# Reordering the row gathers and the weight splits at the entry of the second layer

## The chip, the cores and the metric

One Trainium2 chip, one core. The metric is the device time of one execution in microseconds. All times in the traces are counted from the start of the profiled execution's span. The engines are TensorE (PE), VectorE (DVE), ScalarE (ACT), GpSimd (POOL) and SyncE (SP); SP only issues transfers here, and POOL issues the gathers.

## The reference

Two pre-norm layers over an input of 8 sequences of 256 tokens with 256 features (2048 rows). Each layer adds an attention and then a feed-forward part to the residual stream.

```python
x = x + L0_attn(layernorm(x))   # linear attention with decay, 16 heads of 16
x = x + L0_ffn(layernorm(x))    # 64 experts, 8 per token, capacity 512 rows each
x = x + L1_attn(layernorm(x))   # linear attention with decay, 16 heads of 128, gated
x = x + L1_ffn(layernorm(x))    # silu(x Wg) * (x Wu), then Wd; hidden width 1024
```

In the expert part each token's eight results are weighted and summed:

```python
y_pair = y[e_sorted, safe_pos] * (s_sorted * valid)[:, None]
out = zeros.at[tok_sorted].add(y_pair)
```

In the second layer's attention, q, k, v come from one projection with SiLU, scores are multiplied by a decay table, the heads' outputs are normalized by their mean square, gated by a sigmoid and projected back.

## The kernel before, in words

Matrix products that matter are done in three fp32r passes: each operand is split into a high part (ACT, a copy that rounds) and a low part (DVE, the difference), and PE adds high x high, high x low and low x high.

**Experts.** 64 experts are worked through in a software pipeline. Each result, 512 rows of 256, is stored by SP to `y_rows` in HBM (`store_expert`), which counts `b_stored`.

**Passage to the second layer.** A sequence `q` has two row tiles of 128 tokens. For each of its eight choices `k` (ordered by expert number), POOL gathers the rows from `y_rows` with two indirect transfers, one per row tile (`gather_rows(q, k)`), and DVE adds them with their weights into the residual `X` (`d_combine(q, k)`, two instructions at L1847). `gather_stored` first waits until expert 56 + k is stored, the last that the k-th choice can come from. In this document "tile 0" and "tile 1" are sequences 0 and 1, which make up the first turn; "a pair" is the two gathers of one `(q, k)`. Once tile 0 has its eight choices, DVE takes its statistics, POOL the reciprocal root (`rsqrt`, L599), DVE normalizes, PE transposes (`d_trans3`, L729), ACT and DVE split the result. PE is kept busy with 15 idle products (`keep_warm`) from the time that tile 0's choice 6 is added, and then with 6 more. After seven groups of value products PE transposes tile 1. The order of the additions of the first two sequences is written out by hand in `FIRST_COMBINED`.

**Second layer.** Four turns of two sequences (512 rows). A turn has value products over four weight units V0 to V3 (L983), then 16 heads. In head `h` PE does the scores, the query of head h+1 (L992 for its four high matmuls and L996 for the two with the low weights), key and gate products, the attention (L1044), and the output projection of head h-1. DVE masks the scores, makes low parts (L1606) and applies the gate at L1954, once a head. Turn 0's last head also does the first value products of turn 1, which need V0.

**Weight units.** The weights stand in units: V0 to V3, H0 to H15 (one per head; H(i) also carries 256 words of the output projection of head i-2), O, and in later turns F0 to F7. `ring` has 5 slots for split units. In turn 0 each unit is split once: SP loads its raw words into one of two buffers `raw`, ACT writes the high part (`high_part`, L1317, L1318), DVE the low part (`low_split`, L1606 and L1787). SP then stores the split unit to `wsplit` in HBM for later turns, and loads raw words for the unit two further on. SP does this in the order of the list `UNITS`, turn 0's units, then turn 1's V0 to V3:

```python
def move_unit(n):
    m = split_number(n)
    if m is None:
        load_unit(n)
        return
    store_unit(m)
    if m + 2 < len(SPLITS) and n >= SLOTS:
        load_raw(m + 2)
```

`store_unit` (L508) waits for the unit's low part, `load_raw` is L500, `load_unit` (L518) brings a split unit back into the ring. V0 to V3, H0, H1 and H2 are split before head 0. In the heads of turn 0 ACT does its high part at the start of a head, DVE its low part near the head's end, just ahead of an addition for a later sequence and the gate. The units per head before: H3 at head 0, H4 and H5 at head 1, H6 at head 2, and so on to O at head 12.

Of the kernel before, what the change touches and what calls it, by code (L numbers as in the profile page):

```python
# [24 lines left out]
E, TOPK, FE = 64, 8, 96  # L25
CAP = 2 * T * TOPK // E
CT = CAP // P
H1, HD1 = 16, 128
# [16 lines left out]
SLOTS = 5  # L45
# [67 lines left out]
def build(nc, x, consts, ids, w0, b0qk, b0v, w0out, b0out, slopes0, gatew, moe_in, moe_down,  # L113
          slopes1, w1, norm1, identity, out,
          xhat_rows, slot_ids, y_rows):
    with ExitStack() as ctx:
# [200 lines left out]
        def gather_step(q, k):  # L317

            return 2 * k + q if q < 2 else q * TOPK + k

        FIRST_COMBINED = ([(0, k) for k in range(5)] + [(1, 0), (0, 5), (1, 1), (0, 6), (1, 2), (0, 7)]
                          + [(1, k) for k in range(3, TOPK)])

        def combined(q, k):

            return TB * (FIRST_COMBINED.index((q, k)) + 1) if q < 2 else q * COMB_STEPS + TB * (k + 1)

# [19 lines left out]
        PLACE = {u: n for n, u in enumerate(UNITS)}  # L347
# [254 lines left out]
        def _(pool):  # L602
# [63 lines left out]
            def gather_rows(q, k):  # L666

                after(pool, "d_comb_steps", combined_before(gather_step(q, k)))
                pool.sem_inc(S["pool_carrier"], 1)
                for t in range(TB):  # L670
                    c = column(t, k)
                    pool.indirect_dma_start(  # L672
                        gathered(gather_step(q, k), t), None, y_rows,
                        bass.IndirectOffsetOnAxis(ap=SLOT[:, q, c:c + 1].bitcast(U32), axis=0),
                        bounds_check=E * CAP - 1, oob_is_err=False).then_inc(d_row[q % 2][k], 16)

            def gather_stored(q, k):
                top_expert = E - TOPK + k
                pool.wait_ge(b_stored[0], 16 * (top_expert // 2 + 1))
                pool.wait_ge(b_stored[1], 16 * ((top_expert + 1) // 2))  # L680
                pool.sem_inc(S["pool_carrier"], 1)
                gather_rows(q, k)
# [2 lines left out]
                load_rows(e, e % 2)  # L685
            gather_stored(0, 0)
            load_rows(E - 1, 1)
            for k in range(TOPK - 1):
                gather_stored(1, k)
                gather_stored(0, k + 1)  # L690
            rsqrt(pool, "d_var3", "d_rstd3", var[:], rstd[:], 1)
            gather_rows(1, TOPK - 1)
            rsqrt(pool, "d_var3", "d_rstd3", var[:], rstd[:], 2)

            def dturn(b, ahead, back):
# [491 lines left out]
        def _(act):  # L1187
# [117 lines left out]
            def high_part(n):  # L1305

                m = split_number(n)
                kind, i = UNITS[n][1:]
                act.wait_ge(raw_loaded[m % 2], raw_count(m))
                slot_free(act, n)  # L1310
                src = raw[:, m % 2, :]
                if kind == "O":
                    for j in range(2):
                        ins = nc.scalar.activation(high(n)[:, j * D:(j + 1) * D], src[:, j * D:(j + 1) * D],
                                                   ACT.Copy, scale=nrmh[:, H1 - 2 + j:H1 - 1 + j])
                elif kind == "H" and i >= 2:
                    nc.scalar.activation(high(n)[:, 0:HW], src[:, 0:HW], ACT.Copy)  # L1317
                    ins = nc.scalar.activation(high(n)[:, HW:], src[:, HW:], ACT.Copy, scale=nrmh[:, i - 2:i - 1])  # L1318
                else:
                    words = unit_words(kind, i)  # L1320
                    ins = nc.scalar.activation(high(n)[:, 0:words], src[:, 0:words], ACT.Copy)
                ins.then_inc(S["d_whi"], 1)
# [160 lines left out]
            def dturn(b, back, ffn):  # L1483
                d_front(b, back)
                if ffn:
                    for j in range(HJ):
                        d_hidden(b - 1, j)
                ahead = b + 1 < NP
                if b == 0:
                    high_part(PLACE[0, "H", 2])  # L1490
                d_query(b, 0)
                d_key(b, 0)
                d_value(b, 0)
                d_gates(b, 0)
                for h in range(H1):
                    if b == 0 and h == 0:
                        high_part(PLACE[0, "H", 3])
                    if b == 0 and h == 1:
                        high_part(PLACE[0, "H", 4])
                    if b == 0 and 0 < h <= H1 - SLOTS + 1:  # L1500
                        high_part(PLACE[b, "H", h - 1] + SLOTS)
                    if h > 0:
                        d_high_gated(b, h - 1)
                    d_masked(b, h, 0)
                    if h + 1 < H1:
                        d_query(b, h + 1)
                    elif ahead:
                        d_high3(b + 1, 1)
                    d_masked(b, h, 1)
                    if h + 1 < H1:  # L1510
                        d_key(b, h + 1)
                        d_value(b, h + 1)
                        d_gates(b, h + 1)
                    elif ahead:
                        d_evict(b + 1, 0)
                    if ahead and h + 1 == H1 - 1:
                        d_high3(b + 1, 0)
                    d_square(b, h)
                d_high_gated(b, H1 - 1)
# [17 lines left out]
        def _(dve):  # L1537
# [351 lines left out]
            b_result(E - 1, 1)  # L1889
            for q, k in FIRST_COMBINED[E - COMBINE_FROM:]:  # L1890
                if (q, k) == (0, TOPK - 1):
# [122 lines left out]
            def dturn(b, back, ffn):  # L2014
                ahead = b + 1 < NP
                if b == 0:
                    low_split(PLACE[0, "H", 1])
                    for n in range(EARLY):
                        d_combine(2, n)
                    low_split(PLACE[0, "H", 2])  # L2020
                if back:
                    d_mean_square(b - 1)
                    d_residual(b - 1)
                    d_norm4(b - 1)
                    if b == 1:
                        low_split(PLACE[1, "F", 0])
                    d_low4(b - 1, 0)
                    if b == 1:
                        low_split(PLACE[1, "F", 1])
                    d_low4(b - 1, 1)  # L2030
                    if b == 1:
                        for j in range(2, SLOTS):
                            low_split(PLACE[1, "F", j])
                if ffn:
                    for j in range(HJ):
                        d_hidden(b - 1, j)
                d_low_query(b, 0)
                d_low_key(b, 0)
                d_low_value(b, 0)
                for h in range(H1):  # L2040
                    d_mask(b, h, 0)
                    if h > 0:
                        d_low_gated(b, h - 1)
                    d_low_masked(b, h, 0)
                    if ahead and h == H1 - 1:
                        d_low3(b + 1, 1)
                    d_mask(b, h, 1)
                    if h + 1 < H1:
                        d_low_query(b, h + 1)
                    d_low_masked(b, h, 1)  # L2050
                    if h + 1 < H1:
                        d_low_key(b, h + 1)
                        d_low_value(b, h + 1)
                    if b == 0 and h == 0:
                        low_split(PLACE[0, "H", 3])
                    if b == 0 and h == 1:
                        low_split(PLACE[0, "H", 4])
                    if b == 0 and 0 < h <= H1 - SLOTS + 1:
                        low_split(PLACE[b, "H", h - 1] + SLOTS)
                    if ffn and h == 0:  # L2060
                        d_result(b - 1)
                    if b == 0 and h + EARLY < COLUMNS:
                        n = h + EARLY
                        d_combine(2 + n // TOPK, n % TOPK)
                    if 0 < b and ahead and 1 <= h <= TOPK:
                        for n in (2 * h - 2, 2 * h - 1):
                            d_combine(2 * b + 2 + n // TOPK, n % TOPK)
                    for s in range(2):
                        if ahead and h == NORM3[b][s] - 1:
                            d_stats3(2 * b + 2 + s)  # L2070
                        if ahead and h == NORM3[b][s]:
                            d_norm3(2 * b + 2 + s)
                    if ahead and h == H1 - 2:
                        d_low3(b + 1, 0)
                    d_gate(b, h)
                d_low_gated(b, H1 - 1)
# [19 lines left out]
            d_low3(0, 0)  # L2096
            for q, k in FIRST_COMBINED[FIRST_COMBINED.index((0, TOPK - 1)) + 1:]:
                d_combine(q, k)
# [72 lines left out]
```

## Time and profile before

| | us |
|---|---|
| median of 3 runs | 1379.84 |
| lowest and highest | 1378.02, 1380.42 |
| profiled execution | 1379.06 |
| its span, first to last instruction | 1377.40 |

| engine | busy us | share of the span |
|---|---|---|
| PE matmul | 1260.0 | 91% |
| DVE | 924.1 | 67% |
| ACT | 713.4 | 52% |
| POOL | 410.1 | 30% |

The busy shares are means over all stages. In a timeline row the columns are start, duration, engine and line, operation with tiles, count, and in brackets the idle time of the engine before it and what ended that idle time.

### The profile page before, as it was taken

What the parts mean: (1) busy time and instruction counts of PE and PEld (TensorE: products, weight loads), DVE (VectorE), ACT (ScalarE), POOL (GpSimd) and SP (SyncE); (2) the same over time, 40 slices, a digit from 0 to 9 for tenths busy, and PEclk for the clock granted to TensorE, in tenths of its full rate; (3) what the DMA queues carried; (4) which work ended last, traced back from release to release, by engine and by line L of the source; (5) the groups of instructions that cost most, each with busy time, mean ns of one, the idle gap of its engine ahead of it and who ended that gap; (6) DMA issues with size and microseconds to landing.
All of it is one profiled execution on the core that took longest, in us unless ns stands there. A gap on an engine that the chain in (4) does not pass through costs nothing.

```text
span 1377.4 us, 24340 instructions
## 1 busy us (share of the span) xinstructions
PE 1260.0 (91%) x7942; PEld 1068.5 (78%) x7942; DVE 924.1 (67%) x2002; ACT 713.4 (52%) x1441; POOL 410.1 (30%) x414
## 2 busy tenths in 40 slices
PE   4898874899999999588999999999999999999998
PEld 3566653788888888476888888888889888898887
DVE  5698874777777778636898447875348863556543
ACT  4232214566666667325766546555446564666432
POOL 1067767510111012743342302621206411011100
PEclk9999986999999999889999999999999999999999
DMA  8993234788777888656566385533555433433255
GB/s 318 424 377 136 100 124 154 240 273 300 258 266 264 267 266 293 232 206 225 199 211 233 112 320 192 192 112 122 196 214 199 156 136 129 178 123 123 86 204 186
DMA packets 79948, 287.27 MB, mean 209 GB/s; under 512 B 11888, under 2 KB 29040, under 8 KB 66928
## 3 DMA queue, kind: packets, MB, share of 16 engines
q1 hardware_dynamic: 57488, 216.86, 44.9%
q0 software_dynamic: 21504, 67.13, 14.2%
q10 hardware_dynamic: 864, 2.12, 0.4%
q8 instruction: 50, 0.82, 0.2%
q14 instruction: 42, 0.34, 0.1%
HBM read 172.81 MB, written 113.25 MB: 208 GB/s over the span
## 4 chain that ended last, share of the span: by engine, by line
PE 61%; DVE 14%; issue 9%; POOL 7%; ACT 6%; DMA 2%; ACTq 0%; POOLq 0%; DVEq 0%; another core or an unknown queue 0%; SPq 0%
PE bank L992 11%; PE bank L901 11%; PE bank L983 6%; PE bank L914 6%; PE bank L996 5%; POOL y_rows L574 5%; PE bank L889 4%; PE bank L1059 4%; DVE layer_r L1606 4%; PE bank L1105 3%; DVE X L1847 3%; PE bank L1044 2%; PE bank L1029 2%; ACT layer_r L1210 2%; DVE layer1b L1954 1%
## 5 line engine op out<-in xcount | busy, mean ns | idle before, releaser
L992 PE MATMUL bank<-layer_r,ring 128*128 128x512 f32 x1024 | 288.3, 403 | 4.0 <-issue 2.4
L1606 DVE TENSOR_TENSOR layer_r<-layer1b,layer_r 128x256 fp32r<-128x256 f32 (+1 forms) x352 | 182.4, 544 | 95.6 <-ACT layer_r L1210 41.9
L715 POOL TENSOR_TENSOR layer1b<-layer1b 128x512 f32<-128x512 f32 x60 | 80.1, 1335 | 448.6 <-ACT layer1b L1480 448.6
L992 PEld LDWEIGHTS bank<-layer_r,ring 128*128 128x128 f32 x1024 | 182.0, 189 | 36.7 <-issue 3.2
L901 PE MATMUL bank<-experts_r 128*96 128x512 f32 x768 | 194.8, 402 | 1.5 <-DVE experts_r L1812 1.5
L996 PE MATMUL bank<-layer_r,ring 128*128 128x512 f32 x512 | 158.8, 391 | 0.0
L901 PEld LDWEIGHTS bank<-experts_r 128*96 128x96 f32 x768 | 121.6, 163 | 47.0 <-DVE experts_r L1812 1.7
L574 POOL DMA_INDIRECT y_rows<-layer0b x128 | 132.0, 1032 | 58.5 <-issue 55.7
L1210 ACT ACTIVATE layer_r<-layer1b 128x512 fp32r<-128x512 f32 x96 | 60.6, 631 | 126.0 <-DVE layer1b L1954 73.3
L672 POOL DMA_INDIRECT rows<-y_rows,SLOT x104 | 109.4, 1052 | 38.5 <-issue 27.5
L996 PEld LDWEIGHTS bank<-layer_r,ring 128*128 128x128 f32 x512 | 96.1, 188 | 21.6
L1059 PE MATMUL bank<-ring,layer_r 128*128 128x256 f32 x768 | 108.9, 292 | 1.8 <-DVE layer_r L1606 1.5
L645 POOL DMA_DIRECT2D experts<-y_rows x64 | 34.9, 545 | 251.1 <-PE bank L889 239.7
L914 PEld LDWEIGHTS bank<-experts_r 96*128 96x128 f32 x768 | 100.1, 189 | 8.9 <-DVE experts_r L1830 1.7
L914 PE MATMUL bank<-experts_r 96*128 96x256 f32 x768 | 101.7, 281 | 1.4 <-DVE experts_r L1830 1.4
L1059 PEld LDWEIGHTS bank<-ring,layer_r 128*128 128x128 f32 x768 | 97.2, 193 | 3.3 <-DVE layer_r L1606 3.3
L1210 ACT ACTIVATE experts_r<-experts 96x512 fp32r<-96x512 f32 x64 | 40.4, 632 | 103.9 <-DVE experts L1824 101.7
L983 PE MATMUL bank<-ring,layer_r 128*128 128x512 f32 x384 | 92.4, 395 | 0.1
L1806 DVE TENSOR_TENSOR experts_r<-bank,experts_r 128x512 fp32r<-128x512 f32 x128 | 81.9, 679 | 15.6 <-ACT experts_r L1328 15.6
L1044 PE MATMUL bank<-layer_r 128*128 128x256 f32 x384 | 72.7, 301 | 14.9 <-DVE layer_r L1606 14.5
L983 PEld LDWEIGHTS bank<-ring,layer_r 128*128 128x128 f32 x384 | 71.3, 189 | 14.7 <-DVE layer_r L1606 0.5
L1328 ACT ACTIVATE experts_r<-bank 128x512 fp32r<-128x512 f32 x128 | 69.3, 594 | 22.0 <-PE bank L889 18.6
(155 smaller groups left out, 2345.5 us busy)
## 6 DMA issues: line engine op xcount, KB each, us to landing
ring<-wsplit SPq DMA_DIRECT2D x64, 1024.0 KB, 4.8
y_rows<-D SPq DMA_DIRECT2D x32, 1024.0 KB, 38.5
experts<-y_rows POOLq DMA_DIRECT2D x64, 512.0 KB, 5.3
y_rows<-experts SPq DMA_DIRECT2D x64, 512.0 KB, 3.5
wsplit<-ring SPq DMA_DIRECT2D x20, 1024.0 KB, 4.9
ring<-wsplit SPq DMA_DIRECT2D x18, 768.0 KB, 4.6
experts<-in_moe_in SPq DMA_DIRECT2D x64, 192.0 KB, 4.8
raw<-in_w SPq DMA_DIRECT2D x20, 512.0 KB, 6.0
```

The source lines that it names most:

```text
L574: pool.indirect_dma_start(y_rows, bass.IndirectOffsetOnAxis(ap=scat[b % SENDS][:, c:c + 1].bitcast(U32), axis=0), xh2[b % SENDS][:, c // T ...
L672: pool.indirect_dma_start(gathered(gather_step(q, k), t), None, y_rows, bass.IndirectOffsetOnAxis(ap=SLOT[:, q, c:c + 1].bitcast(U32), axi ...
L901: ins = pe.matmul(bank[2 + 2 * s + w][0:FE, :], W[s][:, at:at + FE], x_[s][:, c, :], start=(n == 0), stop=(n == 3 * DC - 1))
L914: ins = pe.matmul(bank[6 + n][:, t * D:(t + 1) * D], h[s][0:FE, q * P:(q + 1) * P], W[s][0:FE, WE:], start=(k == 0), stop=(k == 2))
L983: ins = pe.matmul(bank[1 + n % 5][:, :], x_[:, c, t * P:(t + 1) * P], W[:, c * 512:(c + 1) * 512], start=(k == 0), stop=(k == 3 * DC - 1))
L992: pe.matmul(o, high(unit)[:, c * step + at:c * step + at + P], x_[:, c, :], start=(c == 0 and x_ is hi), stop=False)
L996: ins = pe.matmul(o, low(unit)[:, c * step + at:c * step + at + P], hi[:, c, :], start=False, stop=(c == DC - 1))
L1044: pe.matmul(o, v[h % 2][:, s, :], p, start=(n == 0), stop=False)
L1059: ins = pe.matmul(bank[6 + t // 2][:, t % 2 * D:(t % 2 + 1) * D], g[h % 2][:, t * P:(t + 1) * P], W[:, at:at + D], start=(h == 0 and t % 2 ...
L1210: nc.scalar.activation(dst, src, ACT.Copy).then_inc(S[done], 1)
L1606: return nc.vector.tensor_tensor(dst, src, hi.bitcast(F32), ALU.subtract)
L1806: nc.vector.tensor_tensor(xlo[s][:, c, :], bank[c][:, :], xhi[s][:, c, :].bitcast(F32), ALU.subtract).then_inc(S["b_xlo"], 1)
```

## The change

POOL's order of gathers: before, tile 1's pairs alternate with tile 0's up to the end. After, three pairs of tile 1 are mixed in, then tile 0's last four pairs go in a row, then two pairs of tile 1, tile 0's reciprocal root, tile 1's last three pairs. DVE's order of additions (`FIRST_COMBINED`) follows. The splits in the heads of turn 0: unit H(h+2) in head h, for heads 1 to 14 (with O in head 14).

```diff
-        FIRST_COMBINED = ([(0, k) for k in range(5)] + [(1, 0), (0, 5), (1, 1), (0, 6), (1, 2), (0, 7)]
+        FIRST_COMBINED = ([(0, k) for k in range(4)] + [(1, 0), (0, 4), (1, 1), (0, 5), (1, 2), (0, 6), (0, 7)]
                           + [(1, k) for k in range(3, TOPK)])
...
-            for k in range(TOPK - 1):
+            for k in range(3):
+                gather_stored(0, k + 1)
                 gather_stored(1, k)
-                gather_stored(0, k + 1)
+            for k in range(4, TOPK):
+                gather_stored(0, k)
+            for k in range(3, 5):
+                gather_rows(1, k)
             rsqrt(pool, "d_var3", "d_rstd3", var[:], rstd[:], 1)
-            gather_rows(1, TOPK - 1)
+            for k in range(5, TOPK):
+                gather_rows(1, k)
             rsqrt(pool, "d_var3", "d_rstd3", var[:], rstd[:], 2)
...
-                    if b == 0 and h == 0:
-                        high_part(PLACE[0, "H", 3])
-                    if b == 0 and h == 1:
-                        high_part(PLACE[0, "H", 4])
-                    if b == 0 and 0 < h <= H1 - SLOTS + 1:
-                        high_part(PLACE[b, "H", h - 1] + SLOTS)
+                    if b == 0 and 1 <= h <= H1 - 2:
+                        high_part(PLACE[0, "H", 0] + h + 2)
...
-                    if b == 0 and h == 0:
-                        low_split(PLACE[0, "H", 3])
-                    if b == 0 and h == 1:
-                        low_split(PLACE[0, "H", 4])
-                    if b == 0 and 0 < h <= H1 - SLOTS + 1:
-                        low_split(PLACE[b, "H", h - 1] + SLOTS)
+                    if b == 0 and 1 <= h <= H1 - 2:
+                        low_split(PLACE[0, "H", 0] + h + 2)
```

## Rows read from the trace of the kernel before

**Rows 1.** Busy time by stretches: length, busy per engine, granted PE clock, DMA, GB/s.
```profile
644.00:648.00 4.00, 3.65 (x20) 3.36 (x20) 3.50 (x7) 2.55 (x6) 1.07 (x1) 0.60 0.02 4
652.00:656.00 4.00, 1.41 (x7) 0.83 (x5) 0.48 (x1) 2.27 (x5) 0.00 (x0) 1.00 1.00 410
660.00:664.00 4.00, 4.00 (x18) 3.81 (x18) 3.79 (x8) 2.01 (x5) 3.27 (x3) 0.50 0.69 231
```

**Rows 2.** Timeline of PE in the passage: warm-up, transposes of tile 0 and tile 1.
```profile
586.88 6.29 PE L736 MATMUL bank<-ident 128*128 128x128 f32 x30 [15.50 <-DVE X L1847]
595.38 0.65 PE L729 MATMUL bank<-ident,layer 128*128 128x128 f32 x4 [2.21 <-DVE layer L1569]
...
608.36 0.60 PE L729 MATMUL bank<-ident,layer 128*128 128x128 f32 x4
```

**Rows 3.** Timeline of POOL in the passage: gathers and tile 0's root.
```profile
571.20 0.99 POOL L672 DMA_INDIRECT rows_first<-y_rows,SLOT  x1 [0.30 <-issue]
...
588.30 1.00 POOL L672 DMA_INDIRECT rows_first<-y_rows,SLOT  x1 [0.30 <-issue]
593.83 0.72 POOL L599 TENSOR_TENSOR rstd<-var,half 128x2 f32<-128x2 f32 x1 [4.52 <-DVE var L1561]
...
596.24 1.02 POOL L672 DMA_INDIRECT rows_first<-y_rows,SLOT  x1 [0.30 <-issue]
```

**Rows 4.** Timeline of DVE in the passage: last additions of tile 0 and tile 1.
```profile
591.37 0.88 DVE L1847 SCALAR_TENSOR_TENSOR X<-rows_first,WGT,X 128x256 f32<-128x256 f32 x2 [3.84 <-DMA rows_first<-y_rows,SLOT]
...
601.66 0.88 DVE L1847 SCALAR_TENSOR_TENSOR X<-rows_first,WGT,X 128x256 f32<-128x256 f32 x2 [0.44 <-DMA rows_first<-y_rows,SLOT]
```

**Rows 5.** Timeline of ACT, first heads of turn 0.
```profile
640.39 0.84 ACT L1317 ACTIVATE ring<-raw 128x768 fp32r<-128x768 f32 x1 [4.98 <-DMA raw<-in_w]
...
653.73 0.84 ACT L1317 ACTIVATE ring<-raw 128x768 fp32r<-128x768 f32 x1 [6.89 <-DMA raw<-in_w]
```

**Rows 6.** Timeline of DVE: gates 0, 3, 10 and 11, a split before gate 11.
```profile
634.98 0.67 DVE L1954 SCALAR_TENSOR_TENSOR layer1b<-layer1b,bank 128x512 f32<-128x512 f32 x1
...
671.95 0.67 DVE L1954 SCALAR_TENSOR_TENSOR layer1b<-layer1b,bank 128x512 f32<-128x512 f32 x1
...
731.57 0.68 DVE L1954 SCALAR_TENSOR_TENSOR layer1b<-layer1b,bank 128x512 f32<-128x512 f32 x1
...
736.73 0.95 DVE L1606 TENSOR_TENSOR ring<-raw,ring 128x768 fp32r<-128x768 f32 x1
737.59 1.51 DVE L1787 SCALAR_TENSOR_TENSOR ring<-raw,nrmh,ring 128x256 fp32r<-128x256 f32 x1
...
739.82 0.67 DVE L1954 SCALAR_TENSOR_TENSOR layer1b<-layer1b,bank 128x512 f32<-128x512 f32 x1
```

**Rows 7.** Timeline of SP's queue: store of expert 63, load of V0.
```profile
572.25 0.33 SPq L481 DMA_DIRECT2D y_rows<-experts  x1
...
747.25 0.76 SPq L518 DMA_DIRECT2D ring<-wsplit  x1
```

**Rows 8.** DMA issues from 571, 586, 604.9, 747.2 and 756: KB, us to landing.
```profile
y_rows<-experts SPq DMA_DIRECT2D x1, 512.0 KB, 4.7
...
rows_first<-y_rows,SLOT POOLq DMA_INDIRECT x3, 2.8
...
rows<-y_rows,SLOT POOLq DMA_INDIRECT x2, 6.7
...
ring<-wsplit SPq DMA_DIRECT2D x1, 1024.0 KB, 7.2
...
ring<-wsplit SPq DMA_DIRECT2D x1, 1024.0 KB, 4.7
```

**Rows 9.** Timeline of PE: a query's low matmuls; V0's products in head 15.
```profile
739.25 0.62 PE L996 MATMUL bank<-layer_r,ring 128*128 128x512 f32 x2
...
764.67 1.64 PE L983 MATMUL bank<-ring,layer_r 128*128 128x512 f32 x6
```

## The prediction

> **What bounds the kernel now.** I read the busy table by stretches first, looking for places where TensorE is idle although it is the engine with most work. Two places stand out: the passage from the experts to the second layer, and the first heads of the second layer's first turn. In the latter PE is busy 1.41 of 4 us in one stretch, and after each pause the granted clock is down (0.60 over 644 to 648, 0.50 over 660 to 664) [rows 1].
>
> Then the timelines of each place. In the passage PE idles 15.50 us, runs its warm-up matmuls, idles 2.21 more and transposes the first normalized tile at 595.38; the second tile follows at 608.36, without a wait [rows 2]. What PE waits for is GpSimd: it issues the gathers one after another, from 571.20 to 588.30 thirteen steps, 1.315 us each. The one at 588.30 is the last that tile 0 needs, since tile 1's gathers alternate with tile 0's. Then it waits 4.52 us for the variance, and the last gather of tile 1 starts at 596.24 [rows 3]. VectorE adds tile 0's last pair at 591.37, 3.07 us after that issue, having waited 3.84 us for it [rows 4].
>
> In the first heads it is ScalarE that stands: 4.98 and 6.89 us at the high part of a weight unit whose raw words have not landed [rows 5]. Only two raw buffers exist, and the load for unit H5 is issued when H3 is split, for H6 when H4 is split. The old order wants H4 and H5 both at head 1 and H6 at head 2, so it outruns the loads. The gated copies, masked copies and queries of that head queue behind the wait, and VectorE and PE wait for them. From head 3 on a head takes 8.25 us, VectorE's loop from one gate to the next (731.57 to 739.82); gate 0 is at 634.98, gate 3 at 671.95, 36.97 us for three heads [rows 6].
>
> **Part 1, the gathers.** No instruction is added or removed. Four pairs of tile 1 (eight gathers) move behind tile 0's last: 588.30 - 8 x 1.315 = 577.8. One wait now bites: this pair needs the store of expert 63, issued at 572.25 [rows 7] and 4.7 us under way [rows 8], so landed at 576.95, while GpSimd gets to the pair at 576.5. With that its second gather starts at 578.4, 9.9 us earlier. Experts 61 and 62 are stored earlier on the same queue and hold GpSimd less. VectorE's list of additions is reordered to match; it stands idle between them before as after. The warm-up matmuls follow tile 0's sixth index (one pair earlier): about 579.8, plus 6.29 us [rows 2] is 586.1.
>
> The reciprocal root is queued on GpSimd, and now behind four gathers of tile 1: 578.4 + 5 x 1.315 = 585.0, against 583.9 when VectorE would have the variance (591.37 to 593.83 is 2.46 us [rows 3, 4]). So 1 us is given back, and tile 0's transposes start at 586.5, 8.9 us earlier, just after the warm-up.
>
> Then tile 1 is late. Behind the root (0.72 us) stand six gathers, the last one starting at 592.4, only 3.8 us earlier than before. The SP queue's stores of the split units start when tile 0 is transposed, so these gathers run beside them. A gather took 2.8 us with the queues nearly empty and 6.7 us in the middle of the stores [rows 8]. I take 6.7, because the stores begin four microseconds before: VectorE adds at 599.1, and with the 4.01 us from tile 0's last addition to its transposes [rows 2, 4], tile 1 is ready at 603.1. PE is there at 586.5 + 12.98 = 599.5 and waits 3.6 us. The gain at this point is 608.36 - 603.1 = 5.3. I charge 1.5 for the clock after the pause (below): part 1 gives 3.8. Bounds: 2.8 us for the gathers means no wait, 8.9; gathers held until as late as before (601.66) means 608.36 - 605.67 = 2.7, less 2.0 for the clock, 0.7.
>
> **Part 2, the splits.** The same 14 splits, their loads and their stores, one per head from head 1 to 14 instead of one at head 0, two at head 1 and one at 2 to 12. At head 1 the unit is H3, whose raw words are long there; H5's load starts with H3's split and has a whole head more. Neither of the two waits remains. Gate 0 loses the split ahead of it; of its 1.4 us I count 0.6, the rest being a wait for that head's square. Later heads follow at VectorE's 8.25, with 0.3 for a high part in front of the first gated copy: 634.35 + 3 x 8.25 + 0.3 = 659.4 instead of 671.95. Gain 12.5, the recovered clock included (bounds 11 with 8.6 us a head, 13). The lead falls from three heads to one: unit H(h+2) is split in head h and multiplied early in head h+1. In the steady head of before the split's last instruction ends at 739.10 [rows 6] and the next query's low matmuls begin at 739.25 [rows 9], so the same place in the order still suffices, and as VectorE sets the pace, a PE wait of some tenths costs nothing; if that cover is gone it is the rival below.
>
> At the turn's end it costs. The SP queue works through the units in order: unit O must be split and stored, and a raw load issued, before the four value units of turn 1 are loaded. O moves from head 12 to head 14. Before, V0's load was issued at 747.25 [rows 7]; two heads later is 763.75; it took 7.2 us [rows 8]: 770.95. PE begins V0's matmuls at 764.67, in head 15, ahead of that head's attention [rows 9]. It has nothing else to do: 6.3 us, less 0.5 for a wait just behind it that vanishes, 5.8. V1 to V3 follow in the queue while PE does V0's work. Bounds: 4.7 us for a load alone [rows 8] gives 3.3; heads 12 to 14 now carry a split of 0.95 + 1.51 us [rows 6] where VectorE had a shorter one or none, and if that delays the split of O by 1.5, it is 7.3.
>
> A pause of this size costs clock too. After the pauses of before the array was granted 0.60 for 4 us and 0.50 for 4 us [rows 1]; of the two levels, 1.2 and 2.4 GHz, that is some 3.2 and 4 us at the lower, a loss of 1.6 and 2.0. I take 2.0 (bounds 0 and 2.2). The Trainium skill, TensorE: Matmul & The Clock Gate, "HAM oscillation", says that a matmul burst behind a DMA wait starts throttled and pays again at each such wait; it speaks against this change, which adds one. With that rule the end of the turn costs 5.8 + 2.0, without it 5.8, and the sum would be 2 us better. Part 2: 12.5 - 7.8 = 4.7 (bounds 1.5 and 9.7).
>
> One page bears on the upper bound: the Trainium skill, SBUF - State Buffer, "Who interferes with whom", lets a VectorE instruction with two SBUF inputs block while GpSimd reads SBUF. By it the splits moved to heads 13 and 14 can each be stretched by up to one GpSimd addition. That is inside the 1.5 above, and the sum does not use it.
>
> **The sum.** The profiled execution took 1379.06 us, 1.66 more than its span and 0.78 under the median of the runs. 1379.06 - 3.8 - 4.7 = 1370.6.
>
> **The rivals.**
> *The new waits stay small* (0.20): tile 1's gathers slip between the stores, and V0 loads in 4.7 us without a lasting low clock. The 2.8 us of the idle queue speaks for it, the full queues against. 1379.06 - 8.9 - (12.5 - 3.3) = 1361.0.
> *The new waits eat nearly all* (0.13): tile 1 lands no earlier than before, and the turn's end costs 7.3 + 2.2. 1379.06 - 0.7 - 3.0 = 1375.4. For it: the stores start earlier by as much as the gathers.
> *No change* (0.06): the raw load, tied to the split two units before, trails ScalarE again one head later. H3's split ends one addition of 0.88 [rows 4] ahead of gate 1 (634.35 + 8.25 + 0.3 = 642.9), at 642.0; with 4.7 to 7.2 us for a transfer [rows 8] H5 lands at 646.7 to 649.2, and its high part must begin near 650 to be done when gate 2 (651.2) ends: 0.8 to 3.3 us of margin. If loads take 2 us longer in every head, the gain of the first heads is handed back over the turn, and the time stays near 1379.
> *Slower* (0.06): PE waits in every head for the low half, as the split is now done only just ahead of its use. The place is the query of head h+1, heads 1 to 13; the margin above is 0.15 us. From 8.5 / 13 = 0.65 us a head it outweighs the rest; at 1.0 us the time is 1383.6. Against it: VectorE sets the pace of the head, and PE's wait lies inside its loop.
> The forecast itself, both new waits at about the size worked out, has 0.55, with 1365 to 1374 as its own range.
>
> **How the numbers follow.** What a measurement here can tell from no change is about 0.2%, 2.8 us. The forecast and the first two rivals are faster, except the outer edge of the second: 0.88 faster, 0.06 same, 0.06 slower. The range from 1361 to 1376 reaches to the first two rivals and leaves out no change, slower, and the outer part of the first.
>
> **What would show it.** Tile 0's transposes 8 to 9 us earlier against the expert loop's end, then a wait of PE for VectorE ahead of tile 1's; no wait of ScalarE for raw words in heads 1 to 3, and 24 to 26 us from gate 0 to gate 3; in head 15 a PE wait of 3 to 7 us for the DMA into the ring, ahead of the value matmuls, with a lower clock behind it. I am wrong if PE waits for the low halves inside the heads, if tile 1 is there in time, or if V0's load is issued before O's store.

## The result, and the profile after

The changed kernel takes 1374.37 us (median of 7 runs, 1373.74 to 1377.91); the kernel before, run beside it on the same chip, 1379.0 (7 runs, 1378.02 to 1380.63). The ratio is 0.9967, with a 95% interval of 0.9956 to 0.9979: 4.6 us less. The profiled execution took 1374.0 us with a span of 1372.3, 5.1 under the span before.

Three instants of TensorE divide the span so that each half of the change has a stage of its own: E, the last transposes of the expert loop (557.07 before); H, the first scores of head 0 (626.92 before); Q, the first square sums of turn 0 (772.67 before). The gathers act between E and H, the splits between H and Q. A stage difference also leaves out that the expert loop ends up to 5 us sooner or later in one execution than in another, which a total contains.

| stage, us | before | after | difference |
|---|---|---|---|
| start to E | 557.07 | 556.66 | -0.41 |
| E to H | 69.85 | 69.40 | -0.45 |
| H to Q | 145.75 | 141.10 | -4.65 |
| Q to end | 604.73 | 605.14 | +0.41 |

There is one profile of each kernel, and stages with the same code differ between profiles: E to H with the new gathers is 68.82 to 69.40 in four kernels of the table below, H to Q with the old splits 144.78 and 145.75. So a stage difference under 1 us decides little.

Nearly everything comes from the splits; the gathers moved a lot inside their stage and left almost nothing of it. The timeline of TensorE after the change, which answers to [rows 2, 9]:

```profile
581.35 5.79 PE L741 MATMUL bank<-ident 128*128 128x128 f32 x30 [10.36 <-DVE X L1848]
587.96 0.66 PE L734 MATMUL bank<-ident,layer 128*128 128x128 f32 x4 [0.82 <-DVE layer L1570]
...
606.07 1.12 PE L734 MATMUL bank<-ident,layer 128*128 128x128 f32 x4 [6.15 <-DVE layer L1570]
...
626.06 0.62 PE L1034 MATMUL bank<-layer_r 128*128 128x256 f32 x3 [0.24 <-DVE layer_r L1607]
...
757.63 2.90 PE L988 MATMUL bank<-ring,layer_r 128*128 128x512 f32 x6 [4.14 <-DMA ring<-wsplit]
...
767.16 0.95 PE L1076 MATMUL bank<-one,layer1b 128*128 128x1 f32 x8
```

Tile 0 is transposed at 587.96 instead of 595.38, 7.4 us earlier. Tile 1 follows at 606.07 instead of 608.36, only 2.3 earlier, behind a wait of 6.15 us that was not there before; and the scores of head 0 come 0.86 earlier. Near the end of the turn stands the second new wait, 4.14 us for V0's load.

GpSimd's timeline shows what delays tile 1 on the issuing side (compare [rows 3]), and VectorE's shows the last additions and the gates (compare [rows 4, 6]):

```profile
556.68 1.00 POOL L672 DMA_INDIRECT rows_first<-y_rows,SLOT  x1 [1.26 <-DMA y_rows<-experts]
...
576.17 1.00 POOL L672 DMA_INDIRECT rows_first<-y_rows,SLOT  x1 [1.74 <-DMA y_rows<-experts]
...
586.39 0.75 POOL L599 TENSOR_TENSOR rstd<-var,half 128x2 f32<-128x2 f32 x1
...
594.34 1.01 POOL L672 DMA_INDIRECT rows_first<-y_rows,SLOT  x1 [0.31 <-issue]
604.53 0.72 POOL L599 TENSOR_TENSOR rstd<-var,half 128x2 f32<-128x2 f32 x1 [9.18 <-DVE var L1562]
...
732.37 1.45 POOL L720 TENSOR_TENSOR layer1b<-layer1b 128x512 f32<-128x512 f32 x1 [6.80 <-ACT layer1b L1485]
...
742.06 1.31 POOL L720 TENSOR_TENSOR layer1b<-layer1b 128x512 f32<-128x512 f32 x1 [5.91 <-ACT layer1b L1485]
```

```profile
602.07 0.88 DVE L1848 SCALAR_TENSOR_TENSOR X<-rows_first,WGT,X 128x256 f32<-128x256 f32 x2 [1.62 <-DMA rows_first<-y_rows,SLOT]
...
633.45 0.69 DVE L1955 SCALAR_TENSOR_TENSOR layer1b<-layer1b,bank 128x512 f32<-128x512 f32 x1 [0.51 <-ACT layer1b L1485]
...
658.38 0.68 DVE L1955 SCALAR_TENSOR_TENSOR layer1b<-layer1b,bank 128x512 f32<-128x512 f32 x1
...
726.57 0.68 DVE L1955 SCALAR_TENSOR_TENSOR layer1b<-layer1b,bank 128x512 f32<-128x512 f32 x1
...
732.59 1.51 DVE L1788 SCALAR_TENSOR_TENSOR ring<-raw,nrmh,ring 128x256 fp32r<-128x256 f32 x1
...
741.43 0.48 DVE L1788 SCALAR_TENSOR_TENSOR ring<-raw,nrmh,ring 128x256 fp32r<-128x256 f32 x1
741.83 1.70 DVE L1570 TENSOR_SCALAR layer<-X,mv,rstd 128x256 f32<-128x256 f32 x2
743.45 0.68 DVE L1955 SCALAR_TENSOR_TENSOR layer1b<-layer1b,bank 128x512 f32<-128x512 f32 x1
...
748.75 0.87 DVE L1788 SCALAR_TENSOR_TENSOR ring<-raw,nrmh,ring 128x256 fp32r<-128x256 f32 x2
```

The last gather of tile 1 starts at 594.34 and is added from 602.07 on, 7.7 us later. The view of DMA issues gives the same for the gathers issued from 592 to 594.2, beside two stores of split units (columns: KB each, median us from issue to landing):

```profile
wsplit<-ring SPq DMA_DIRECT2D x2, 1024.0 KB, 12.1
rows_first<-y_rows,SLOT POOLq DMA_INDIRECT x2, 7.7
```

Gates 0 and 3 of the first heads (633.45 and 658.38) are 24.93 us apart, against 36.97 before [rows 6]. ScalarE does its high parts without a wait, where it had stood for 4.98 and 6.89 us [rows 5]:

```profile
639.78 0.83 ACT L1322 ACTIVATE ring<-raw 128x768 fp32r<-128x768 f32 x1
...
647.66 0.83 ACT L1322 ACTIVATE ring<-raw 128x768 fp32r<-128x768 f32 x1
```

SP's queue at the end of the turn is as forecast: the store of the split unit O, a raw load behind it, and only then V0's load, which before was issued at 747.25 [rows 7]:

```profile
749.65 0.61 SPq L508 DMA_DIRECT2D wsplit<-ring  x1
750.31 0.60 SPq L500 DMA_DIRECT2D raw<-in_w  x1
751.03 2.54 SPq L518 DMA_DIRECT2D ring<-wsplit  x4
```

Busy time by stretches (columns as in [rows 1]) shows the clock behind the two new waits: 0.51 granted where tile 1 is transposed, 0.58 and 0.57 from V0's products on. In the first heads PE is now busy through the whole stretch from 652 to 656, where it had 1.41 us of 4 before [rows 1].

```profile
605.00:610.00 5.00, 3.93 (x12) 3.29 (x13) 1.43 (x3) 0.81 (x2) 3.89 (x5) 0.51 0.20 56
652.00:656.00 4.00, 4.00 (x29) 3.68 (x28) 3.52 (x9) 3.73 (x9) 0.07 (x1) 1.00 0.86 274
756.00:760.00 4.00, 2.37 (x6) 1.92 (x7) 0.00 (x0) 0.00 (x0) 0.00 (x0) 0.58 1.00 424
760.00:764.00 4.00, 4.00 (x22) 3.90 (x21) 0.60 (x1) 1.19 (x2) 0.56 (x1) 0.57 0.91 381
```

### The profile page after: what moved, and what is told of

It reads as the page before. It is cut to its first block, busy times and chain, and to the rows that moved or that the text cites. A ratio compares the mean times of both kernels' runs of the same rounds, so it can differ in the third digit from the quotient of the medians.

```text
span 1372.3 us, 24336 instructions
## 1 busy us (share of the span) xinstructions
PE 1260.1 (92%) x7942; PEld 1067.9 (78%) x7942; DVE 926.2 (67%) x2002; ACT 712.8 (52%) x1441; POOL 407.8 (30%) x414
## 4 chain that ended last, share of the span: by engine, by line
PE 62%; DVE 14%; issue 9%; POOL 6%; ACT 6%; DMA 2%; another core or an unknown queue 0%; ACTq 0%; POOLq 0%; DVEq 0%; SPq 0%
PE bank L906 12%; PE bank L997 11%; PE bank L919 6%; PE bank L988 6%; PE bank L1001 5%; POOL y_rows L574 5%; PE bank L894 4%; PE bank L1064 4%; DVE layer_r L1607 4%; PE bank L1110 3%; DVE X L1848 3%; PE bank L1049 2%; PE bank L1034 2%; ACT layer_r L1215 2%; DVE layer1b L1955 1%
```

## The experiments

Stages of the profiled execution of each, in us, and the ratio to the kernel before on the same chip:

| kernel | E to H | H to Q | Q to end | ratio, 95% interval |
|---|---|---|---|---|
| before | 69.85 | 145.75 | 604.73 | |
| after | 69.40 | 141.10 | 605.14 | 0.9967 (0.9956 to 0.9979) |
| gathers only | 68.95 | 144.78 | 605.33 | 0.9998 (0.9985 to 1.001) |
| splits only | 70.04 | 141.22 | 604.70 | 0.9983 (0.9971 to 0.9996) |
| lead of two heads | 69.00 | 134.92 | 605.20 | 0.9932 (0.9916 to 0.9948) |
| stores held | 65.64 | 141.89 | 604.77 | 0.9939 (0.9919 to 0.9958) |
| V0 ahead of O | 68.82 | 135.14 | 604.71 | 0.9941 (0.9921 to 0.9961) |
| idle products | 68.39 | 140.88 | 605.20 | 0.996 (0.9945 to 0.9974) |
| lead of two, stores held | 63.71 | 134.89 | 605.19 | 0.9895 (0.9878 to 0.9911) |
| the same, GpSimd filled | 62.97 | 134.88 | 605.17 | 0.9892 (0.9878 to 0.9907) |

### The gathers alone

The changed kernel with the old places of the splits:

```diff
-                    if b == 0 and 1 <= h <= H1 - 2:
-                        high_part(PLACE[0, "H", 0] + h + 2)
+                    if b == 0 and h == 0:
+                        high_part(PLACE[0, "H", 3])
+                    if b == 0 and h == 1:
+                        high_part(PLACE[0, "H", 4])
+                    if b == 0 and 0 < h <= H1 - SLOTS + 1:
+                        high_part(PLACE[b, "H", h - 1] + SLOTS)
...
```

> Only part 1 of the change: the new order of gathers and additions, with the old places of the splits. Theory A (the two parts are separate and add; part 1 is worth little, since tile 1's last gather lands late and PE waits for it): tile 0's transposes some 7 us earlier than before, tile 1's about 2 us earlier after a PE wait of about 6 us, the first head's scores within 1 us of before; time 0 to 1 us below before. Rival B (part 1 carries about half of the 4.6 us): 2 to 3 us below before, and head 0 starts by as much earlier.

Measured: 1378.89 us (12 runs), ratio 0.9998 with an interval that holds 1. TensorE's timeline repeats the passage of the changed kernel, down to a wait of 6.12 us before tile 1:

```profile
590.00 0.66 PE L734 MATMUL bank<-ident,layer 128*128 128x128 f32 x4 [0.73 <-DVE layer L1574]
...
608.13 1.12 PE L734 MATMUL bank<-ident,layer 128*128 128x128 f32 x4 [6.12 <-DVE layer L1574]
...
628.19 0.62 PE L1034 MATMUL bank<-layer_r 128*128 128x256 f32 x3 [0.24 <-DVE layer_r L1611]
```

Its expert loop ends 2.2 us later than before, so E to H is the reading: 68.95, 0.9 less than before, and by total nothing that can be measured. The gathers are worth about 1 us at most. ScalarE's two waits are back too, as the old splits bring them: 4.96 us at 641.64 and 7.12 at 655.21. The trace puts the second down to PE, but the raw load issued at 648.88 took 6.3 us to land, which is 655.2.

### The splits alone

The kernel before with only the two hunks of the splits.

> Only part 2 of the change: splits of unit H(h+2) in head h, with the old order of gathers and additions. Theory A: 12.5 us gained from gate 0 to gate 3, 7 to 8 us lost from gate 11 to the end of the turn (a PE wait of about 4 us for V0's load and a lower clock behind it); time 4 to 5 us below before, the whole of the change. Rival B (half of the gain comes from the gathers): 2 to 3 us below before.

Measured: 1376.5 us (12 runs), ratio 0.9983. By the stage the whole effect is there: H to Q 141.22, 4.5 less than before, with the same wait for V0:

```profile
630.68 0.62 PE L1029 MATMUL bank<-layer_r 128*128 128x256 f32 x3 [0.24 <-DVE layer_r L1602]
...
762.42 2.90 PE L983 MATMUL bank<-ring,layer_r 128*128 128x512 f32 x6 [4.33 <-DMA ring<-wsplit]
...
771.90 0.95 PE L1071 MATMUL bank<-one,layer1b 128*128 128x1 f32 x8
```

By total only 2.0 of it shows (1376.5 against 1378.45), close to the 2 to 3 that the rival had named. The twelve times run from 1373.0 to 1380.9; in the profiled one, 1378.3, E is at 560.64, 3.6 us later than before. That shift lies ahead of anything that was changed, so the total of this run decides little and the stage decides.

### The splits one head earlier

A lead of two heads in place of one, so that V0's load can start one head sooner (the same in the low half):

```diff
-                    if b == 0 and 1 <= h <= H1 - 2:
-                        high_part(PLACE[0, "H", 0] + h + 2)
+                    if b == 0 and h <= H1 - 3:
+                        high_part(PLACE[0, "H", 0] + h + 3)
```

> The changed kernel with unit H(h+3) split in head h, heads 0 to 13, so that O is split in head 13 instead of 14 while still one split is done per head. Theory A (V0's load is late only because the SP queue works through O's store first): V0's load is issued about 8 us earlier, lands before PE asks, no PE wait in head 15 and no low clock there; 5 to 6 us below the changed kernel, about 1369; ScalarE does not wait for raw words, gate 0 to gate 3 stays at 25 us. Rival B (the load is late because the queues are full at the turn's end): the PE wait shrinks by less than half, time within 2 us of the changed kernel. Rival C (the gain of the first heads came from the small lead, not from one split per head): ScalarE waits for raw words again in heads 1 to 3 and the first heads lose 5 us or more.

Measured: 1368.67 us (6 runs), ratio 0.9932. O is stored at 741.42, V0's load issued at 742.80, and the wait is gone, and the slow clock with it: the six products take 1.64 us instead of 2.90.

```profile
752.91 1.64 PE L988 MATMUL bank<-ring,layer_r 128*128 128x512 f32 x6
...
760.90 0.95 PE L1076 MATMUL bank<-one,layer1b 128*128 128x1 f32 x8
```

H to Q is 134.92, 6.2 less than with the change. One raw wait of 1.68 us returns (at 666.06) and costs nothing that shows: a lead of two is still slow enough for two raw buffers, if the splits come one to a head.

### V0 ahead of O in SP's queue

Splits as in the changed kernel; only the order in which SP works through the units differs, V0 and V1 ahead of O:

```diff
-            for n in range(len(UNITS)):
+            order = list(range(len(UNITS)))
+            v0, o = PLACE[1, "V", 0], PLACE[0, "O", 0]
+            order[o:v0 + 2] = [v0, v0 + 1, o]
+            for n in order:
```

> The changed kernel, splits where the change puts them, but the SP queue loads V0 and V1 of turn 1 ahead of O's store. Theory A (V0 is late only for its place behind O in SP's queue): the loads are issued right behind H15's store and raw load, some 8 us earlier; no PE wait in head 15; head 0's scores to the square sums of turn 0 take 135 to 136 us instead of 141.1; time about 5 us below the changed kernel. Rival B (it needs the ring slot or the bandwidth): the wait stays above 2 us.

Measured: 1368.2 us (6 runs), ratio 0.9941. SP's timeline has the two loads ahead of O's store, which stays at its old time; TensorE's has no wait at V0:

```profile
743.36 1.93 SPq L518 DMA_DIRECT2D ring<-wsplit  x2
...
750.09 0.61 SPq L508 DMA_DIRECT2D wsplit<-ring  x1
```

```profile
753.71 1.64 PE L991 MATMUL bank<-ring,layer_r 128*128 128x512 f32 x6
```

H to Q is 135.14, as with the longer lead. So neither the ring's slot nor the rate of the transfers kept V0 back, but its place behind O's store, which waits for the split in head 14. The wait and what it brings were worth 6.0 us (141.10 - 135.14).

### The stores held back

SP begins the stores of the split units when tile 1 is transposed, not tile 0:

```diff
-            sp.wait_ge(S["d_x3T"], 1)
+            sp.wait_ge(S["d_x3T"], 2)
```

> The changed kernel with SP's stores of the split units held until tile 1 is transposed instead of tile 0. Theory A (tile 1's gathers are slow because the stores run beside them): the last three pairs of tile 1 land in about 3 us instead of 7 to 8, the last addition of tile 1 comes about 3 us behind the last issue, PE waits 1 to 2 us instead of 6 and the clock does not fall; 5 to 6 us below the changed kernel, about 1369. Rival B (the pairs are late because they are issued late behind tile 0's and the root): the landing times stay above 6 us or the PE wait stays above 4 us; time within 1.5 us of the changed kernel.

Measured: 1371.37 us (6 runs), ratio 0.9939. The gathers issued from 596 to 600 land in 2.9 us instead of 7.7, and PE's wait before tile 1 shrinks from 6.15 to 1.34 us:

```profile
rows_first<-y_rows,SLOT POOLq DMA_INDIRECT x3, 2.9
```

```profile
592.54 0.66 PE L734 MATMUL bank<-ident,layer 128*128 128x128 f32 x4 [1.28 <-DVE layer L1570]
...
605.85 0.66 PE L734 MATMUL bank<-ident,layer 128*128 128x128 f32 x4 [1.34 <-DVE layer L1570]
...
626.54 0.63 PE L1034 MATMUL bank<-layer_r 128*128 128x256 f32 x3 [2.37 <-DVE layer_r L1607]
```

Tile 1 is 13.3 us behind tile 0 instead of 18.1, and its transposes take 0.66 instead of 1.12: the clock is kept. Two microseconds come back as a wait of 2.37 at head 0, where it was 0.24: the stores, now later, run beside the next sequence's gathers (8.2 us to land for those issued from 609 to 612, against 2.8 with the change), and VectorE waits for those ahead of head 0's low parts:

```profile
621.06 0.88 DVE L1848 SCALAR_TENSOR_TENSOR X<-rows,WGT,X 128x256 f32<-128x256 f32 x2 [1.41 <-DMA rows<-y_rows,SLOT]
623.39 0.89 DVE L1848 SCALAR_TENSOR_TENSOR X<-rows,WGT,X 128x256 f32<-128x256 f32 x2 [1.45 <-DMA rows<-y_rows,SLOT]
```

E to H is 65.64, 3.8 less than with the change and short of the 5 to 6 expected, by that wait. The six times run from 1367.5 to 1374.9 and the loop of the profiled one ends at 560.90, so again the stage is the firmer number.

### The wait for tile 1 filled with idle products

22 products that nothing uses, just before tile 1's transposes; no result depends on them.

```diff
                     d_values(b, range(2, 7))
+                    keep_warm(bank[7], 22)
                     d_trans3(b, 1)
```

> The changed kernel with 22 idle matmuls of PE between the seventh value group and tile 1's transposes (they add no result). They fill about 5.5 us of the 6.1 us wait. Theory A (the pause costs clock besides its length): tile 1's transposes at the same time as in the changed kernel, behind them the clock stays at 1.00, and from tile 1's transposes to head 0's scores it takes 18.6 us as before the change, instead of 20.0; about 1.4 us below the changed kernel, which total times will hardly show. Rival B (the 1.4 us are something else, as a wait for evictions): the stretch keeps its 20 us.

```profile
605.75 0.66 PE L734 MATMUL bank<-ident,layer 128*128 128x128 f32 x4 [1.29 <-DVE layer L1571]
...
624.32 0.62 PE L1034 MATMUL bank<-layer_r 128*128 128x256 f32 x3 [0.24 <-DVE layer_r L1608]
```

```profile
605.00:610.00 5.00, 4.21 (x19) 3.24 (x20) 1.39 (x3) 1.68 (x3) 3.96 (x4) 1.00 0.26 73
```

The granted clock over 605 to 610 is 1.00 instead of 0.51. From tile 1's transposes to head 0's scores it is 18.57 us, against 19.99 with the change and 18.56 before (626.92 - 608.36). So tile 1's wait costs 1.4 us of clock on top of its own length, and the idle products win exactly that back. By total (1372.11 us, 5 runs, ratio 0.996) the step is too small to be told from the changed kernel's ratio.

### Both remedies

The lead of two heads, and the stores held only until tile 1's last addition, which is 4 us sooner than its transposes:

```diff
-            sp.wait_ge(S["d_x3T"], 1)
+            sp.wait_ge(S["d_comb_steps"], combined(1, TOPK - 1))
```

> The changed kernel with splits of H(h+3) in head h and SP's stores of the split units held until tile 1's last addition. Theory A (the two late waits are separate): tile 1's last addition about 3 us behind its last issue, PE wait for tile 1 under 2 us, no wait for H1's split at head 0, no wait for V0; some 3 to 5 us below the same splits without holding (1368.7), 1363 to 1366. Rival B (the held stores collide with the raw loads or the gathers for the next sequences): a PE wait of 2 us or more at head 0 or ScalarE waiting for raw words, and no more than 2 us gained.

```profile
604.75 0.66 PE L734 MATMUL bank<-ident,layer 128*128 128x128 f32 x4 [1.32 <-DVE layer L1570]
...
623.92 0.63 PE L1034 MATMUL bank<-layer_r 128*128 128x256 f32 x3 [0.86 <-DVE layer_r L1607]
```

Measured: 1364.29 us (4 runs), ratio 0.9895. The two remedies act on different stages, and neither takes from the other: over the changed kernel they gain 5.7 in the one (69.40 - 63.71; 3.8 with the longer hold) and 6.2 in the other (141.10 - 134.89; as much with the lead alone). Head 0's wait for VectorE is 0.86 instead of 2.37.

### GpSimd's wait for a store filled

The same, with the pair (1, 3) moved in front of tile 0's pairs 6 and 7, where GpSimd waits 1.74 us for an expert's store:

```diff
-            for k in range(4, TOPK):
+            for k in range(4, 6):
                 gather_stored(0, k)
-            for k in range(3, 5):
-                gather_rows(1, k)
+            gather_stored(1, 3)
+            for k in range(6, TOPK):
+                gather_stored(0, k)
+            gather_rows(1, 4)
```

> The kernel of the run before, with one pair of tile 1 moved ahead of tile 0's last two pairs, to fill GpSimd's wait for the store of expert 62, so that only one pair of tile 1 stands between tile 0's last pair and its reciprocal root. Theory A (GpSimd's issue and that wait set tile 1's end now): tile 0's transposes within 1 us, the root no longer behind gathers, tile 1's last issue 1 to 2 us earlier; 0 to 2 us below the kernel without this. Rival B (tile 0 sets it): 1 us slower.

```profile
588.29 0.66 PE L736 MATMUL bank<-ident,layer 128*128 128x128 f32 x4
...
601.49 0.66 PE L736 MATMUL bank<-ident,layer 128*128 128x128 f32 x4 [1.22 <-DVE layer L1572]
...
620.65 0.62 PE L1036 MATMUL bank<-layer_r 128*128 128x256 f32 x3 [0.85 <-DVE layer_r L1609]
```

Measured: 1363.14 us (4 runs), ratio 0.9892. GpSimd no longer waits at that place (0.30 us before 577.04), and E to H falls by another 0.74, little more than the same code varies; by total it can't be told from the kernel above. It has the lowest median of the study, by the ratio 1.1% under the kernel before.

## Why the prediction held, and where it did not

The time lies in the predicted range, and both new waits came where they were forecast. The sum was 8.5 us of gain and 5.1 of the span (4.6 by the medians) came. So the median, 1374.37, lies 0.4 above the forecast's own range (1365 to 1374) and nearer to the second rival's 1375.4 than to its 1370.6. The missing 3.4 belong to one term.

**The gathers, forecast 3.8, measured 0.4 to 1.0.** The waits came where they were placed, and three sizes were off in the same direction. GpSimd's wait for a store was taken as 0.6 us at the pair that needs expert 63, with the words that earlier experts hold GpSimd less. That step failed: there was no wait at that pair, but 1.74 us at the pair ahead, which needs expert 62, and 1.26 for an earlier expert at 556.68 (0.3 of each is the gap between any two gathers). The store of 62, issued at 568.97, took 6.2 us to land rather than the 4.7 of the row used, and GpSimd went on 1.0 us behind that landing. So tile 0 gained 7.4 instead of 8.9, and tile 1's last gather started at 594.34 instead of 592.4. Then the landing: 6.7 was taken from the nearest row, and 7.7 measured. Together tile 1 was ready 3.0 later than forecast (606.07 against 603.1), PE waited 6.15 instead of 3.6, and the clock took 1.4 (forecast 1.5; the idle products show it). The term that was mis-sized is tile 1's lateness: of the 5.3 forecast there 2.3 came, and after the clock 0.86 were left, half of them from an expert loop that ended 0.4 sooner. The run with the stores held shows that the larger part of the cause is the meeting of gathers and stores: without it the gathers land in 2.9 us and the stage is 3.8 shorter. Both ends had been named (8.9 and 0.7), and the outcome lies at the lower one, whose condition came: tile 1's last addition at 602.07, no earlier than before (601.66).

**The first heads, forecast 12.5, measured 12.7.** From head 0's scores to gate 3 it was 45.03 before and is 32.32 now. Both raw waits are gone, the heads run at VectorE's pace, and no wait for low halves arose inside the heads that matters (five waits on PE at the attention line, 2.4 us in all, the longest 0.6). The price between gates 3 and 11 is 0.3.

**The turn's end, forecast 7.8, measured 7.7, with other parts.** From gate 11 to the square sums it was 32.85 before and is 40.59 now. V0's load was forecast for 751.25 (763.75 less the 12.5) and issued at 751.03. But the wait was 4.14 and not 5.8, because PE came to it 2.1 us later: without the wait V0's products would start 26.92 behind gate 11 (753.49 - 726.57), against 24.85 before. Head 12 now carries a full split where it had O's shorter one, head 13 one where it had none, and they last 8.69 and 8.19 us from gate to gate instead of 7.19 and 6.75. The prediction had this lateness as a possible delay of the load, not as one that shortens the wait. From V0's products to the square sums it takes 1.53 more (9.53 against 8.00). In this the wait of 0.48 at 767.36 is gone, which the prediction had taken off the 6.3, so the low clock costs 2.0, as forecast:

```profile
767.36 0.62 PE L1044 MATMUL bank<-layer_r 128*128 128x256 f32 x3 [0.48 <-DVE layer_r L1606]
```

So 2.1 + 4.1 + 1.5 stands for 5.8 + 2.0. The sum is right though the wait is not, because PE goes on when the load lands: its issue was right within 0.2 us and it took 6.5 us, 7.2 being the forecast, so what the wait lost, the heads took. The rule of the Trainium skill that the text weighed (TensorE: Matmul & The Clock Gate, "HAM oscillation", a burst behind a DMA wait starts throttled) agrees with the trace: 0.58 and 0.57 granted behind the wait, and 1.64 instead of 2.90 us for the same six products in the runs that remove it.

**The rivals.** That the new waits stay small fell for the changed kernel, and is what the last two experiments make of it. That they eat nearly all was near the truth for the gathers (0.4 to 1.0 against its 0.7) and not for the splits (4.7 against its 3.0). The return of the raw waits fell: none is left in the changed kernel, and single ones of 1.2 to 1.7 us in other runs (713.37 in the splits alone, 666.06 with the lead of two, 710.80 with the stores held) moved no stage by more than 0.8. The slower outcome fell with the waits for low halves.

**Open.** Why the expert loop ends up to 5 us later in some executions of kernels that don't differ there; and with it how much of the splits' 4.5 us shows in the median of that run alone. Where the time goes can be read. With the stores held and with both remedies it is lost in the first layer: GpSimd waits 10.65 and 9.65 us (at 118.23 and 117.53) for a transfer to `y_rows`, against 2.00 before, and PE then waits 4.06 and 3.06 us (at 129.73 and 129.03) for rows that need GpSimd's root. In the splits alone most of it is lost among the first eight experts. What makes the transfers late in one execution and not in another is not known.

## What to carry to other kernels

A transfer that is made earlier is worth only what the consumer behind it can use: ask first what the earlier finish sets off (here stores that met the second tile's gathers), and price the later transfers from a full queue, at its slow end. A queue that works through its entries in a fixed order makes a late producer delay every load behind it, so put loads whose data are long there ahead of a store that still waits. A split spread evenly at one per head frees an engine from two buffers' limit, but choose the lead so that the list also ends early.

## What the runs showed of the hardware

A gather of 128 rows lands 2.9 us after issue when the stores are held and 7.7 beside two 1 MB stores of the SP queue, which themselves take 12.1. GpSimd's queue and SP's are different queues, and yet the one's load sets the other's time.

GpSimd went on 1.0 us after the landing of the store that it waited for (landed at 575.2, next gather at 576.17).

Beside its own length, a wait of TensorE of 6.15 us cost 1.4 us (0.51 granted behind it), and one of 4.14 us 2.0 (0.58 and 0.57); 22 idle products in the first win its 1.4 back.

VectorE's last split instruction took 1.51 us in head 12 (732.59), beside GpSimd's addition at 732.37, and 0.48 in head 13 (741.43), where that addition comes only at 742.06. This agrees with the Trainium skill, SBUF — State Buffer, "Who interferes with whom", by which a VectorE instruction with two SBUF inputs contends with a GpSimd instruction that reads SBUF. The splits moved to heads 13 and 14, for which the prediction had allowed such a stretch, were both spared: 0.48 for the one, 0.87 for both instructions of O at 748.75. But in head 13 the addition met VectorE's next instructions, the two at 741.83: 1.70 us, against 0.73 in the run with a lead of two (741.31), where the addition comes only at 742.04. The gate follows it directly, so 1.0 of the 1.4 us that head 13 lasts longer is this.
